# A third first layer moved between a score and the product with the values

## The edit

In the early bundles the third `hidden` moves from slot 5 to slot 6, behind that slot's transposed score and score and ahead of the product with the values. Its turn at psA is listed at 5.9 in place of 5. The second `expert` moves from 7.5 to 6.5, also in the early bundles only. The programs of the other engines stay as they were.

```diff
-        TILE_USES = [(3.5, "first", "x"), (5, "first", "h"), (5, "second", "h"), (5, "third", "h")]
+        TILE_USES = [(3.5, "first", "x"), (5, "first", "h"), (5, "second", "h"), (5.9, "third", "h")]
...
-                    5: (tile_step(0, hidden), tile_step(1, hidden), tile_step(2, hidden),),
-                    6: (tile_step(0, expert),), 7.5: (tile_step(1, expert),), 9.5: (tile_step(2, expert),)}
+                    5: (tile_step(0, hidden), tile_step(1, hidden), tile_step(2, hidden, range(LATE, len(START))),),
+                    6: (tile_step(0, expert),), 6.5: (tile_step(1, expert, range(LATE)),),
+                    7.5: (tile_step(1, expert, range(LATE, len(START))),), 9.5: (tile_step(2, expert),)}
+            BETWEEN = {6: (tile_step(2, hidden, range(LATE)),)}
...
                     b, i = at_slot(n, s + LEAD)
                     if b is not None:
                         score(b, i)
+                    tiles(n, s, BETWEEN)
                     b, i = at_slot(n, s - LAG_V)
                     if b is not None and i % 2 == 0:
                         times_v(b, i // 8, i // 2 % NT)
```

## What the kernel has to compute

```python
scores = jnp.einsum('bqhd,bkhd->bhqk', q, k) / jnp.sqrt(jnp.float32(Dh))
attn = jax.nn.softmax(scores, axis=-1)
ctx = jnp.einsum('bhqk,bkhd->bqhd', attn, v)
...
h1 = jax.nn.gelu(jnp.einsum('td,edf->etf', xt, W1) + b1[:, None, :])
ye = jnp.einsum('etf,efd->etd', h1, W2) + b2[:, None, :]
```

## The kernel as it stood

| | |
|---|---|
| time, median of 3 runs | 965.1 us (963.3 to 966.69) |
| the profiled execution, its own time | 970.3 us |
| its span in the profile | 968.6 us |
| PE busy | 816.3 us, 84% of the span |
| DVE busy | 687.5 us, 71% |
| ACT busy | 598.1 us, 62% |
| POOL busy | 416.8 us, 43% |
| granted TensorE clock, mean | 0.903 of full speed |
| chain that ended last | PE 47%, DVE 21%, ACT 18%, issue 7% |

### One profiled run, no edit

How to read it: one execution, slowest core, us unless ns; L and a number is a source line. 1 busy time by engine, 2 the same in 40 slices (tenths; PEclk the granted TensorE clock), 3 DMA queues, 4 the chain that set the end, 5 groups by cost and what they waited for, 6 DMA issues and landing times.

```text
span 968.6 us, 16011 instructions
## 1 busy us (share of the span) xinstructions
PE 816.3 (84%) x5376; PEld 514.1 (53%) x5376; DVE 687.5 (71%) x1379; ACT 598.1 (62%) x1016; POOL 416.8 (43%) x496
## 2 busy tenths in 40 slices
PE   3668999798989998889999999998998888798872
PEld 1535464345455654345556555655565554378871
DVE  5468768967897789678877888788875665435533
ACT  2124546544977785448876887688768775465431
POOL 6535341446244435553533453546542223024354
PEclk9775889967999999779999999999999998599987
DMA  6601422991422200005233321153335620112233
GB/s 189 184 11 49 134 74 75 348 278 34 172 90 92 99 22 17 9 32 182 91 101 108 101 94 58 33 186 101 104 99 197 210 80 30 36 50 67 86 82 82
DMA packets 101968, 99.02 MB, mean 102 GB/s; under 512 B 7504, under 2 KB 88831, under 8 KB 101887
## 3 DMA queue, kind: packets, MB, share of 16 engines
q1 hardware_dynamic: 97790, 89.60, 29.1%
q0 software_dynamic: 4096, 8.40, 2.8%
HBM read 59.48 MB, written 38.49 MB: 101 GB/s over the span
## 4 chain that ended last, share of the span: by engine, by line
PE 47%; DVE 21%; ACT 18%; issue 7%; POOL 3%; another core or an unknown queue 2%; DMA 1%; SPq 0%; DVEq 0%; POOLq 0%; ACTq 0%
PE psV L1268 9%; PE psB L1256 8%; DVE QA L1557 7%; ACT PT L1037 6%; PE psY L1347 5%; PE psA L1116 4%; ACT H L1065 4%; PE psA L1184 3%; PE psA L1104 3%; PE psB L1240 3%; PE psA L1337 3%; PE psA L1169 3%; ACT L1065 3%; PE psB L1337 2%; DVE RW L1493 2%
## 5 line engine op out<-in xcount | busy, mean ns | idle before, releaser
L1557 DVE TENSOR_REDUCE QA<-psB 128x2 f32<-128x1024 f32 x256 | 312.1, 1220 | 131.9 <-PE psB L1240 122.0
L1037 ACT ACTIVATE PT<-psB 128x1024 f32<-128x1024 f32 x256 | 261.9, 1023 | 138.1 <-PE psB L1256 123.9
L1256 PE MATMUL psB<-Q,KT 32*128 32x512 f32 x512 | 135.3, 524 | 36.2 <-ACT PT L1037 20.6
L1240 PE MATMUL psB<-KT,Q 24*128 24x512 f32 x512 | 137.9, 533 | 28.3 <-DVE QA L1557 27.7
L1268 PE MATMUL psV<-PT,VA 128*32 128x512 f32 x1024 | 149.6, 658 | 0.6
L1347 PEld LDWEIGHTS psY<-WB,H 128*128 128x128 f32 x792 | 100.2, 199 | 39.1 <-ACT H L1065 23.8
L1347 PE MATMUL psY<-WB,H 128*128 128x128 f32 x792 | 112.4, 290 | 9.9 <-ACT H L1065 7.3
L857 POOL DMA_INDIRECT YG<-outs,IDX x64 | 64.0, 1001 | 118.6 <-ACT PT L1037 55.8
L1256 PEld LDWEIGHTS psB<-Q,KT 32*128 32x128 f32 x512 | 50.1, 192 | 119.8 <-ACT PT L1037 78.0
L844 POOL DMA_INDIRECT pairs<-ZM,IDX x64 | 65.2, 1018 | 61.4 <-ACT PT L1037 44.9
L1337 PE MATMUL psA<-MX,WB 128*128 128x128 f32 x536 | 72.0, 287 | 16.9 <-ACT H L1065 16.9
(11 more groups left out here) (200 smaller groups left out, 1406.7 us busy)
## 6 DMA issues: line engine op xcount, KB each, us to landing
WB<-w_rows SPq DMA_DIRECT2D x61, 578.0 KB
pairs<-XT SPq DMA_DIRECT2D x2, 5120.0 KB, 18.3
outs<-XT SPq DMA_DIRECT2D x2, 5120.0 KB, 33.5
XT<-pairs SPq DMA_DIRECT2D x99, 64.0 KB
outs<-YT SPq DMA_DIRECT2D x99, 64.0 KB
w_rows<-WB SPq DMA_DIRECT2D x8, 578.0 KB, 3.4
RW<-w_rows SPq DMA_DIRECT2D x8, 578.0 KB
RW<-in_L_attn_x_dram SPq DMA_DIRECT2D x8, 256.0 KB, 3.0
```

Of the source, the lines that this page charges most:

```text
L1037: act.activation(PT[:, (c % 2) * G + j:(c % 2) * G + j + 2, :], psT, ACT.Exp, scale=SCALE).then_inc(t_taken.sem, 1)
L1240: pe.matmul(dst[:, h, :], chunk(Q1[r, g, :], c), KT[r, g, :], start=True, stop=True).then_inc(s_full.sem, 1)
L1256: pe.matmul(psT[:, h, :], chunk(KT[r, g, :], c), Q2[r, g % 2, :], start=True, stop=True).then_inc(t_full.sem, 1)
L1557: dve.tensor_reduce(QA[:, c, g * G + j:g * G + j + 2, RM], plain(b, i), AX_X, ALU.max).then_inc(s_taken.sem, 1)
```

## Timing with the edit

Slower: a run takes 1.1% more time than it did.

The kernel with the change took 974.08 us (median of 10 runs, 968.23 to 980.55), the kernel before beside it 963.81 us (958.54 to 969.59): a ratio of 1.011, with a 95% interval of 1.0073 to 1.0148. The change makes the kernel slower by about 1%. Comparisons leave out executions that lie over 1.5% above the fastest of their kernel.

The account below looks back on a forecast made before the run. With PE, DVE and ACT all nearly full, idle time striking PE and DVE together was taken to count: at most 23 x 0.9 = 21 us, some 60% kept as 12 us, giving 953 us, range 944 to 962.

Parts of the forecast that it names:

- the first GELU's bank: After two first layers, PE stands still 1.01 us until the first GELU gives back the bank the third writes.
- a third layer behind the scores would end no later: Third layer moved behind the scores still ends near 455.35 us; ACT's GELU, table load and exponential still end at 458.86.
- VectorE's maximum: In each early bundle, DVE gets its maximum about 0.9 us sooner because the score no longer waits behind the third layer.
- the scores as 1.0 us of filling: In PE's wait before the third first layer, the transposed score and score, 1.0 us, fill the 1.01 us gap.
- room for the second expert: Before the next score PE waits 1.01 us for the exponential; the second expert's second layer (1.1 us) fills most of it.
- that freed time is worth its length: Per early bundle, 0.9 us saved by DVE and about 1.0 by PE; at most 21 us, some 60% kept: 12 us.
- The rival that came true in part: Third layer ends later, exponentials come some 0.3 us x 23 late, nothing recovered: 972 us; slower by over 0.3%: chance 0.09.

Follow-up runs that it names:

- second trace: The unaltered change run again beside the kernel before on one chip, with the clocks of both: ratio 1.0106 (1.0051 to 1.016).

## Afterwards

### Why the prediction was wrong

The forecast was 953 us, faster; measured were 974 us against 964. About half of the loss lies in the order of work, and its main cause is the second expert (the second layer of a bundle's middle tile, 1.05 us on TensorE): it now stands ahead of the next transposed score, where TensorE had 0.18 us of idle time in the bundle read and not the 1.0 us that the prediction counted on. Moved there alone it made the kernel slower by 1.17%, and 18 early bundles at full clock longer by 8.5 us in sum; the third first layer moved alone made them longer by 1.3 us. The other half goes with a lower granted clock, whose cause stays open. The gain that was forecast, time freed on TensorE, was worth little where it was freed. The four bundles of a turn of 32 slots are named here by the slot of the turn in which their third first layer now stands: 6, 14, 22 and 30. The example is a bundle at slot 30.

**What held.** The prediction said that after two first layers TensorE waits for the first GELU's bank, and that a third layer behind the scores would end no later, with the GELU, the table load and the exponential behind it on time. In three bundles of four this is so: the exponential of slot 6 starts 7.24 to 7.25 us after that of slot 5 in both kernels. VectorE's maximum did come about 1.0 us sooner in the bundle read.

On ScalarE's row the Trainium skill, page "ScalarE: Activation LUTs", section "What ACT_TABLE_LOAD costs", gives 1283 ns for a table load, and the trace agrees: 1.28 us. The page adds a drain of about 1380 ns for every switch; here the load starts 0.02 us behind the last GELU (455.30 plus 1.14 against 456.46) and the exponential 0.01 us behind the load (456.46 plus 1.28 against 457.75), so the measurement decides, and a switch is counted as 1.28 us.

**First failed step: the scores as 1.0 us of filling.** The transposed score and the score were added up as two pieces of 0.5 us. They run side by side: they start at 453.05 and 453.06 us, use other rows of the array (other slices of 32 partitions in the kernel's text), and take 0.43 us of TensorE's order together. The wait of 1.01 us shrank to 0.58, not to nothing. The Trainium skill, page "TensorEngine Tiling (Array Packing)", section "Key Properties", says that tiles operate independently, and the trace agrees: two pairs of matmuls of about 0.5 us took about 0.5 us. When the third layer was put between the two, the score stood alone and cost its own 0.43 us again.

**Second failed step, the main one: room for the second expert.** The prediction said that TensorE waits 1.01 us for the exponential ahead of the next score, so that the second expert's 1.1 us would nearly fit. That wait was the weight load's, which runs ahead of the matmuls. The matmul's own row in the timeline of before says 0.18:

```profile
458.92 0.50 PE L1256 MATMUL psB<-Q,KT 32*128 32x512 f32 x2 [0.18 <-ACT PT L1037]
```

With the move, the work from the product with the values to that score grew from 3.02 us (458.92 less 455.72, less the wait of 0.18) to 3.84 (459.03 less 455.19), so by 0.82 us. The room was 0.44 us, by which the product with the values starts sooner, and 0.18 us of wait. The rest, 0.20 us, is a late transposed score, and the exponential behind it is late by 0.20 us (9.08 us against 8.88). In the bundle at slot 14 of a turn TensorE had no idle time and the exponential is 0.42 us late, but that bundle makes the delay up before it ends. With the second expert moved alone, without the 0.44 us, these delays are 0.64 and 0.86 us and the kernel is slower by 1.17% (0.3 to 2.0%). With the second expert put back alone, both delays are gone and the kernel is slower by 0.5% (0.1 to 0.9%), most of it with a lower clock: at an equal clock 1.1 us are left. The intervals of these times are wide, and the full-clock bundles in the traces agree: 8.5 us more with the second expert moved alone, 1.3 with the third layer alone, 4.0 with both. So the second expert's new place ahead of the next transposed score is the main cause of the part of the loss that lies in the order of work.

**Third failed step: that freed time is worth its length.** The prediction took 0.9 to 1.0 us a bundle as a gain and discounted it to 60%. It was worth little. With the second expert put back alone, TensorE's wait for the GELU was 0.45 us shorter and VectorE had its maximum 1.0 us sooner, and the bundle still took 22.70 us against 22.67: TensorE waited 0.63 us for the exponential in place of 0.18. With three quarters of the second expert's layer left out, the kernel was no faster (0.05 to 0.74% slower, at a mean clock of 0.907 against 0.913), and 18 bundles at full clock took 1.5 us less in sum. With three quarters of the third GELU left out, ScalarE's stretch was 0.77 us shorter and the kernel was the same within the interval (0.6% faster to 0.2% slower, at a mean clock of 0.906 against 0.913); 17 bundles at full clock took 3.5 us less in sum, 0.2 us each. By this, TensorE and ScalarE hand the pace to each other in these bundles within a few tenths of a microsecond, so that little of either one's saving comes through. That TensorE was busy for 90% and ScalarE for 86% of a period (20.68 and 19.78 of 22.94 us before) was no sign of 10% to win. Of TensorE's freed time only the bundle at slot 14 gave some back: its period is 0.42 us shorter in the change and 0.66 us shorter with the second expert cut.

**The rival that came true in part.** The prediction's way to a slower end was a third layer that comes late and delays every exponential behind it, at 972 us. (By its own terms, 1.0 less 0.8, the delay is 0.2 us and not 0.3, and the sum 969 to 970 us. That the measured 974 us lie near is chance: the delay was a part of the loss alone.) It happens in one bundle of four, at slot 22: its score waits for VectorE's maximum, and the third layer, now behind that score in TensorE's fixed order, waits too. Timeline of after:

```profile
528.22 0.50 PE L1240 MATMUL psB<-KT,Q 24*128 24x512 f32 x2 [0.67 <-DVE QA L1560]
...
528.65 1.16 PE L1337 MATMUL psA<-MX,WB 128*128 128x128 f32 x8
...
529.84 1.14 ACT L1065 ACTIVATE H<-psA,WB 128x128 f32<-128x128 f32 x4 [0.68 <-PE psA L1337]
```

ScalarE waits 0.68 us where it waited 0.28, and the exponential is 0.41 us late. This stays with the second expert put back, where the four bundles at slot 22 are each 0.4 us longer, and goes when the third layer stands ahead of the score.

**What the sum is.** At full clock the change adds 4.0 us over 18 of the 23 bundles: 3.3 at slot 30, 2.3 at slot 22, 0.1 at slot 6, and 1.7 less at slot 14. In a second trace of it two of the 18 bundles have a mean granted clock of 0.93 and are 1.0 and 2.1 us longer than in the first; the other 16 add 1.8 us there and 2.1 in the first trace. At an equal clock the runs of one chip differ by 4.9 us. The other half of the 10 us goes with a mean granted clock of 0.907 in place of 0.915. The prediction had no term for the clock. What makes it lower stays open: other orders of the kernel had a lower clock too. Most of the time below full clock lies outside the stretches in which the early bundles follow one another: in the second trace of the change the mean clock is 0.84 up to 253 us, 0.81 from 376 to 447 us and 0.84 to 0.85 from 760 us on, where the last of the early bundles run, and 1.00 and 0.99 between.

In the bundle at slot 30, 0.45 of the 0.65 us arise later, behind a scan on VectorE, after which VectorE takes its next maximum:

```profile
467.90 1.09 POOL L762 TENSOR_TENSOR RW<-RW 128x512 f32<-128x512 f32 x1
468.51 1.56 DVE L1481 TENSOR_TENSOR_SCAN RW<-RW 128x512 f32<-128x512 f32 x1
...
468.45 1.09 POOL L762 TENSOR_TENSOR RW<-RW 128x512 f32<-128x512 f32 x1
468.63 1.99 DVE L1484 TENSOR_TENSOR_SCAN RW<-RW 128x512 f32<-128x512 f32 x1
```

The first two rows are of before, the others of after. The scan takes 1.08 us and the time for which this addition on GpSimd still runs beside it: 0.48 us before, 0.91 after. The traces take the scan's share and the late exponential's apart. In the second trace of the change, the bundles with a scan of 1.99 or 2.00 us are 0.67 to 0.69 us longer than before, and one with 1.54 us, at the same late exponential and full clock, is 0.21 us longer. With the second expert cut short no exponential is late, and the bundles with a scan of 1.98 to 2.07 us are still 0.45 to 0.55 us longer, the two with 1.50 and 1.57 us not at all. What shifts GpSimd's addition against the scan was not tested alone.

### What to carry to other kernels

Read the wait on the matmul's own row: the weight load waits earlier, while matmuls still run, and its idle time is not room for more work. Small matmuls on other rows of the array cost their common time, not their sum, so look at when the next instruction starts. Where two engines hand the pace to each other, work placed ahead of the instruction that the other one waits for costs at once, and work taken away behind it gains only what both engines can use; ask for each move which instruction of another engine stands behind it.

### What the runs showed of the hardware

The scores of one slot, four matmuls of 24 or 32 rows and 512 columns, take 0.43 us of TensorE's order, and the score's two alone take the same 0.43 us. The scan on VectorE, one instruction of one shape, took 1.56 us in one bundle of before and 1.99 us in the same bundle of after, with GpSimd at work beside it both times. In 39 of the 40 such scans in the early bundles of the eight traces, its length is 1.08 us plus the time for which GpSimd's addition, begun earlier, still runs beside it (0.30 to 0.99 us), within 0.01 us. The time of this kernel follows the mean granted clock: the straight lines on the last chip give 6 to 7 us for each 0.01, between executions of the same program, and those on the two other chips 4 to 6.5.
